# One 2 MB weight load of a GNN and mixture-of-experts kernel, split unevenly over the DMA engines

### What does this kernel compute?

```python
x = x + _L0_gnn_ref(_layernorm(x), edge_index, edge_type_5, L0_gnn_edge_type_weights, wq, bq, ...)
...
def _L0_ffn_ref(x, gate_w, w1, w2):
    gate_logits = jnp.einsum('bsd,ed->bse', x, gate_w)
    top_v, top_i = jax.lax.top_k(gate_logits, TOP_K)
    gates = jax.nn.softmax(top_v, axis=-1)
    combine = jnp.sum(jax.nn.one_hot(top_i, NUM_EXPERTS) * gates[..., None], axis=-2)
    out = jnp.zeros_like(x)
    for e in range(NUM_EXPERTS):
        h = jax.nn.relu(jnp.einsum('bsd,fd->bsf', x, w1[e]))
        y = jnp.einsum('bsf,df->bsd', h, w2[e])
        out = out + combine[..., e, None] * y
    return out
...
x = x + _L0_ffn_ref(_layernorm(x)[None], L0_ffn_gate_w, L0_ffn_w1, L0_ffn_w2)[0]
```

### What does the change do?

Of the ten moves of job 0, the one that starts at chunk 22 (two chunks, 128 rows of 16 KB) is now issued as five transfers on the same queue: partitions 32 to 127 as one, and partitions 0 to 31 as four transfers of eight rows each, partitions i, i+4, ..., i+28. A transfer of eight rows runs on eight of the 16 DMA engines. TensorE waits until all five have landed. No other transfer changes, and neither do the bytes.

```diff
+UNEVEN = 22
+SIDE = 4
...
             def first_job(c, n, s):
 
                 src = layer(0, c // RING, c % RING)[:, CHUNK * (c % W1C):CHUNK * (c % W1C + n)]
-                sp_.dma_start(slot(s, n), src).then_inc(first_job_in[c], 16)
+                if c == UNEVEN:
+                    sp_.dma_start(slot(s, n)[T32:P, :], src[T32:P, :]).then_inc(first_job_in[c], 16)
+                    for i in range(SIDE):
+                        sp_.dma_start(slot(s, n)[i:T32:SIDE, :], src[i:T32:SIDE, :]).then_inc(first_job_in[c], 16)
+                else:
+                    sp_.dma_start(slot(s, n), src).then_inc(first_job_in[c], 16)
...
+            def landed(c):
+
+                return 16 * (1 + SIDE) if c == UNEVEN else 16
...
-                        pe.wait_ge(first_job_in[u * RING + k], 16)
+                        pe.wait_ge(first_job_in[u * RING + k], landed(u * RING + k))
...
-                        pe.wait_ge(first_job_in[u * RING + W1C + i], 16)
+                        pe.wait_ge(first_job_in[u * RING + W1C + i], landed(u * RING + W1C + i))
```

### What does the profiler show before the change?

The page is one execution under the profiler, slowest core; times in us unless marked ns, Lnnn a source line. Parts: engine busy times, 40 slices in busy tenths (PEclk is TensorE's granted clock), DMA queues, the critical chain, the costliest instruction groups (busy, mean ns, idle before and its releaser), DMA issues.

```text
span 703.3 us, 8582 instructions
## 1 busy us (share of the span) xinstructions
PE 446.3 (63%) x3888; PEld 164.9 (23%) x3888; DVE 96.8 (14%) x239; ACT 53.0 (8%) x127; POOL 3.9 (1%) x10
## 2 busy tenths in 40 slices
PE   5999978991466655555456656565455556665466
PEld 2556644230112111121112111121112111211111
DVE  8805734100000000000000000000000000000000
ACT  3123411000000000000000000000000000000001
POOL 2000000000000000000000000000000000000000
PEclk9999996996777777777677777787787767778799
DMA  9999999999999999999999999999999999999996
GB/s 342 438 416 433 431 425 428 431 446 432 437 429 430 429 447 432 421 447 430 429 436 440 425 432 432 440 425 436 432 444 429 425 447 429 429 436 440 410 414 255
DMA packets 9549, 299.06 MB, mean 425 GB/s; under 512 B 1443, under 2 KB 1635, under 8 KB 2100
## 3 DMA queue, kind: packets, MB, share of 16 engines
q1 hardware_dynamic: 8976, 298.49, 98.8%
q10 hardware_dynamic: 518, 0.19, 0.1%
q0 software_dynamic: 32, 0.04, 0.0%
HBM read 298.32 MB, written 0.39 MB: 425 GB/s over the span
## 4 chain that ended last, share of the span: by engine, by line
DMA 58%; PE 37%; DVE 3%; issue 1%; ACT 0%; DVEq 0%
DMA ring<-in_w 53%; PE bank L1059 19%; PE bank L831 9%; DMA ring<-in_w_end 4%; PE bank L1021 3%; PE bank L1045 3%; DMA x_s<-in_x 1%; PE bank L958 1%; PE bank L843 1%; PE bank L850 0%; PE bank L947 0%; DVE stat L507 0%; DVE smx L636 0%; DVE ring L638 0%; DVE ring L646 0%
## 5 line engine op out<-in xcount | busy, mean ns | idle before, releaser
L1021 PE MATMUL bank<-ring,xT 128*32 128x512 f32 x1024 | 142.8, 719 | 104.9 <-DMA ring<-in_w 104.5
L1059 PE MATMUL bank<-ring,qk 128*32 128x512 f32 x960 | 136.0, 718 | 104.8 <-DMA ring<-in_w 104.0
L1021 PEld LDWEIGHTS bank<-ring,xT 128*32 128x32 f32 x1024 | 34.9, 129 | 211.2 <-DMA ring<-in_w 116.5
L1059 PEld LDWEIGHTS bank<-ring,qk 128*32 128x32 f32 x960 | 34.9, 129 | 193.4 <-issue 191.2
L831 PE MATMUL bank<-ring,qk 128*32 128x256 f32 x576 | 42.4, 380 | 0.8 <-DVE qk L660 0.7
L834 PE MATMUL bank<-ring,qk 128*32 128x256 f32 x192 | 42.4, 380 | 0.0
L1045 PE MATMUL bank<-x_s,sc 128*96 128x512 f32 x62 | 34.6, 640 | 12.2 <-DVE x_s L798 11.4
L787 DVE COPY qk<-bank 128x512 f32<-128x512 f32 x14 | 9.7, 692 | 236.5 <-PE bank L1033 236.5
L798 DVE COPY x_s<-bank 128x512 f32<-128x512 f32 x14 | 9.7, 692 | 225.1 <-PE bank L1059 225.1
L831 PE MATMUL bank<-ring,xT 128*32 128x256 f32 x432 | 34.7, 400 | 0.6 <-ACT xT L398 0.6
L468 ACT ACTIVATE qk<-bank 128x512 f32<-128x512 f32 x16 | 9.6, 597 | 336.3 <-PE bank L1021 336.3
(11 more groups left out here) (190 smaller groups left out, 180.9 us busy)
## 6 DMA issues: line engine op xcount, KB each, us to landing
ring<-in_w SPq DMA_DIRECT2D x8, 4096.0 KB, 24.7
ring<-in_gnn_w SPq DMA_DIRECT2D x6, 2048.0 KB, 29.6
ring<-in_gnn_w SPq DMA_DIRECT2D x3, 4096.0 KB, 29.8
ring<-in_w SPq DMA_DIRECT2D x4, 2048.0 KB, 19.6
ring<-in_gnn_w SPq DMA_DIRECT2D x4, 1024.0 KB, 10.5
ring<-in_w SPq DMA_DIRECT2D x4, 1024.0 KB, 21.3
ring<-in_w_end SPq DMA_DIRECT2D x3, 1024.0 KB, 26.9
ring<-in_w_end SPq DMA_DIRECT2D x2, 512.0 KB, 26.5
```

The costliest lines, as they stand in the source:

```text
L1021: last = mm(ps_h[SLOTS * j:SLOTS * (j + 1), :], xg[:, k, :], w[:, HALF * j:HALF * (j + 1)], start=(k == 0), stop=(k == W1C - 1))
L1059: last = mm(ps_y[d][SLOTS * j:SLOTS * (j + 1), :], h_T[:, P * c + SLOTS * j:P * c + SLOTS * (j + 1)], w[:, j, :], start=(c == 0), stop=(c ...
```

### How fast was the old version?

| | |
|---|---|
| median of 3 runs | 705.74 us (705.38 to 705.95) |
| profiled execution, its own time | 705.11 us |
| its span | 703.3 us |
| TensorE busy | 446.3 us (63%) |
| VectorE / ScalarE busy | 96.8 us (14%) / 53.0 us (8%) |
| share of the DMA queue of SyncE | 98.8% of 16 engines' span, 298.49 MB |
| mean granted TensorE clock | 0.806 of full speed |

### What was expected?

The prediction took the DMA stream to bound the kernel to its end, and the late engines to lose 32 KB each, worth 1.24 us: 705.74 - 1.24 = 704.5 us, range 703.7 to 707.0, with no change within 0.2% likeliest (0.45).

### What happened to the run time?

Change in run time: +1.1%.

The changed kernel takes 713.44 us (median of 5 runs, 711.24 to 713.87) against 705.74 us before: a ratio of 1.0108, 95% interval 1.0097 to 1.0119, or 7.7 us more. The profiled execution took 713.71 us, its span is 711.9 us.

What follows compares the result with a forecast made beforehand.

Steps and rivals of the forecast that it cites:

- The DMA stream bounds the kernel to its end: Whole kernel: weight transfers set the time, last the load of in_w_end, 25.28 us up to 698.82, while TensorE waits.
- The change leaves the bytes as they are, and more issues cost nothing: Changed move: same bytes; four added issues, 0.33 us each, cost nothing on a queue that is far ahead.
- Moving two 16 KB rows from one engine to another is worth 1.24 us: Changed move: eight engines gain 32 KB, eight lose 32 KB; at 64 KB each in 2.48 us, 1.24 us.
- more if 96 rows spread worse than 128: Changed move: remark that the end could come later than 707.0 us if 96 rows spread worse; no size given.
- the rival: End of kernel: the late engines gain the rows, so the end is 1.24 us later, 707.0 us; slower given 0.20.
- The late engines: Last landing: about seven engines work 4.5 us longer; two chances in three they lose rows and end 1.24 us sooner.
- The range, 703.7 to 707.0 us: Whole kernel time: range around 704.5 us; upper end is 705.74 + 1.24 = 707.0 us.

### Why was the prediction wrong?

The main cause of the measured outcome: a transfer of partitions 32 to 127 doesn't run at the rate of one of 128 partitions. While it is in the queues all 16 DMA engines stay busy, but the core moves about 200 to 230 GB/s instead of 416 to 472. In the 20 us around the changed move 276 GB/s were moved instead of 435, which is 7.3 us of transfer, and the kernel took 7.7 us longer (713.44 against 705.74 us; 8.6 us between the two profiled executions). With the 96-row transfer alone, and the four small ones left out, the kernel still took 711.55 us against 705.40, with the same slow stretch. With the four small ones alone, and the 96 rows left out, there was none, and it took 701.75 us.

What makes it slow is where the rows are written. Four transfers of eight partitions that lie four apart ran at full rate; the same 32 rows as four transfers of eight adjacent partitions brought the rate down to 220 GB/s and took 4.8 us more. Two transfers of 64 partitions, in which every engine has the same load, halved the rate as well (713.27 us), and did so too when their rows were read from elsewhere in HBM with another pitch (713.80 us). So the number of engines, the evenness of their load and, for the halves, the place in HBM are out as causes of the slow stretch, and the destination is left. That two engines meet at one part of SBUF is inferred from this and from packets that take about 1.2 us instead of 0.61; the profile doesn't name the engines. It may not be all of it: in the changed kernel every one of the 194 packets of 16 KB that start from 126.18 to 140.72 us is slow, also those of the 128-row move ahead, when only some of the engines can have been in the cut transfer.

The Trainium skill, SBUF — State Buffer, section Door 1: The DMA port swizzle, says that bits 2 to 4 and bit 6 of the partition number choose one of 16 ports, so that partitions 64 to 127 reach only eight and adjacent partitions share one in fours. The runs agree: halves of the partitions at half the rate, eight partitions four apart at full rate, eight adjacent ones slow. The Trainium skill, DMA: Bandwidth & Descriptors, section The descriptor swizzle, says that in a transfer of 128 partitions each engine writes to one port. The kernel before agrees: 2 of its 512 packets of 16 KB in that stretch took over 0.75 us.

Point by point:

- The DMA stream bounds the kernel to its end. Right: the chain still ends in the loads of in_w_end, and a delay of 8.1 us at the start of job 1 (182.77 instead of 174.69 us) was still one of 8.6 us at the last landing (707.43 instead of 698.82 us). Nothing made it up, since the transfers set the pace in between.
- The change leaves the bytes as they are, and more issues cost nothing. Right: 298.49 MB before and after, and the kernel with the four small transfers alone shows no cost but that of bytes.
- Moving two 16 KB rows from one engine to another is worth 1.24 us. This is the step that failed. It priced every row as it runs in a transfer of 128 partitions, where it takes 0.61 us, and took it that cutting a transfer by partitions moves load and does nothing else. In the 96-row transfer a row takes about twice that, and its engines slow others that are on other moves: 194 packets were slow, of which the changed move has at most 128. Beside the 7.3 us that this cost, the expected 1.24 us is small. "more if 96 rows spread worse than 128" stood as a side remark to the rival, without a price and without its own chance, where it was the main term.
- The late engines: the prediction read from the DMA shares that about seven engines, a fixed half, work on for 4.5 us to the end, and gave two chances in three that the eight which gain rows are the early ones. Part of the share that it read so, 0.44 in 698 to 699 us, is the storing of the output, whose packets of 1 and 2 KB start at 696.4 us. A stretch that it didn't read shows it, as the share rises again after 0.47:

```profile
696.00:697.00 1.00, 0.61 (x4) 1.00 0.80 268
```

By the packets of 4 KB and more, which are those of the weights, seven to nine engines are on the weights from 695.0 to 696.8 us, and at most three in the last 0.7 us. So the last landing is that of a few engines and not of a half. Gaining rows made it later: at most three engines are left for the last 3.4 us in the changed kernel, 2.3 us with the four small transfers alone and 2.6 us with their rows adjacent, but for 0.5 to 0.8 us in the five kernels whose engines have equal loads. This is one execution of each, and its size isn't settled: the profiled execution of the changed kernel loses 1.5 us by it (below), but by the medians adding the four small transfers to the 96-row one costs 7.70 - 6.15 = 1.55 us, of which their bytes are 1.2.
- The range, 703.7 to 707.0 us: its upper end came from the same 1.24 us, and its lower end wasn't worked out. A single way of being slower, not bounded by that term, would have had to widen it.

The packets add up to the whole. Between the two profiled executions the last landing moved by 8.6 us: 7.1 us are the slow packets (7.3 us added per engine against 0.2 before), and 1.5 us are engines that end further apart (in the last 15 us before the last landing an engine is without weights for 4.1 us on average, before for 2.6). The same sum explains the kernel that loads 96 and 32 rows on all engines: its profiled execution lands 8.1 us later than before, of which 7.6 us are slow packets and 0.5 us the engines' ends. Its median, 9.2 us above before, comes from longer executions, which have no trace.

Why more packets were slow than the cut transfer has is in part on record. The engines were 4 us apart: the first started on packets of 16 KB at 121.0 us, and the last ended the 32 KB packets ahead of them at 125.0 us. The slow packets begin at 126.2 us, when the first engine has had time for the eight rows of the move at chunk 20 (8 x 0.61 us from 121.0) and enters the changed one; at least 36 of the 128 packets of the move at chunk 20 are slow. So the first engines to enter the cut transfer slow others that are still on a whole one, and 194 packets of 1.2 us on 16 engines are the 14.5 us from the first entry to the last leaving. Open: how the engines hold up each other. No run changed how far apart they are, and none names the engine of a packet.

### What carries over to other kernels?

Cut a large load by columns or by whole moves, and keep all 128 partitions in each transfer; if a part of the partitions must be loaded, choose partitions that lie four apart rather than adjacent ones (shown here for transfers of eight rows). Before shifting load between DMA engines, price the new shape itself: a gain of 1 us in balance is small beside 2 MB at half rate (128 x 0.61 / 16 = 4.9 us more by an estimate from the packets, and 7 us and more as measured). A DMA share near 1.00 says that engines are occupied, not that they move bytes: read the GB/s beside it.

### What did the runs show of the hardware that was not expected?

- A 1.5 MB transfer of 96 partitions costs 7.4 us of transfer time beyond its bytes in a full queue, and two of 64 partitions (435 - 252) / 435 x 20 = 8.4 us by the same measure (273 and 252 GB/s over 20 us, against 435).
- The slowdown spreads to transfers with the good shape that are in flight beside it: 194 to 228 packets are slow (most take 1.0 to 1.4 us, the longest 1.9, against 0.61), where the cut transfers have 96 to 128. In the changed kernel no packet of 16 KB that starts in the 14.5 us runs at 0.61 us.
- Four engines that should meet at one part of SBUF didn't take four times as long: with eight adjacent partitions the longest packet took 1.7 us, not 2.4 us, while 136 packets were slow instead of 32.
- After 700 us of one full queue the engines don't end together: at most three of them are left for the last 2.3 to 3.4 us where eight engines had more rows than the others, and for 0.5 to 0.8 us where all had the same (one execution of each kernel).
